# TensorE goes over constants at six places of a fused Mamba-2 and FFN kernel

**Profile.** One profiled execution on the slowest core, in us unless ns is written; L12 is line 12 of the kernel. 1 busy time (PEld: TensorE's weight loads), 2 busy tenths in 40 slices (PEclk: granted clock), 3 DMA queues, 4 the chain that ended last, 5 costly groups with the idle time before them and its releaser, 6 DMA issues.

```text
span 928.4 us, 16398 instructions
## 1 busy us (share of the span) xinstructions
PE 858.1 (92%) x5512; PEld 742.8 (80%) x5512; DVE 698.9 (75%) x1588; ACT 554.3 (60%) x1014; POOL 71.4 (8%) x105
## 2 busy tenths in 40 slices
PE   4669798899999999999999999999999999999997
PEld 3448677787898888887888789888888788888886
DVE  6776878787879688886878787877879687857453
ACT  4844687458735776548735775559636774566232
POOL 2110000200020000200020000200020000100000
PEclk9897989899999999999999999999999999999999
DMA  4421440015101420023001420133001410130010
GB/s 144 132 76 39 128 124 24 12 58 161 35 24 68 121 85 23 25 75 139 34 23 68 126 79 23 45 90 128 11 23 69 150 57 12 58 104 1 1 35 12
DMA packets 37578, 61.32 MB, mean 66 GB/s; under 512 B 3264, under 2 KB 25888, under 8 KB 37536
## 3 DMA queue, kind: packets, MB, share of 16 engines
q1 hardware_dynamic: 37104, 60.76, 20.5%
q10 hardware_dynamic: 432, 0.03, 0.0%
HBM read 51.94 MB, written 4.64 MB: 61 GB/s over the span
## 4 chain that ended last, share of the span: by engine, by line
PE 65%; DVE 10%; DMA 9%; issue 7%; ACT 5%; POOL 3%; SPq 1%; DVEq 0%; POOLq 0%; ACTq 0%
DMA dec<-spread 7%; PE gate_bank L540 5%; PE up_bank L540 5%; PE up_bank L542 5%; PE up_bank L541 5%; PE gate_bank L542 5%; PE gate_bank L541 5%; PE mixer L540 5%; PE down L540 4%; PE down L541 4%; PE down L542 4%; PE mixer L541 4%; PE mixer L542 4%; PE mixer L607 3%; ACT dec L770 2%
## 5 line engine op out<-in xcount | busy, mean ns | idle before, releaser
L540 PE MATMUL down<-wd_hi,in_hi 128*128 128x256 f32 x512 | 144.1, 282 | 0.7 <-DVE in_lo L1068 0.7
L541 PE MATMUL down<-wd_lo,in_hi 128*128 128x256 f32 x512 | 142.9, 279 | 0.0
L542 PE MATMUL down<-wd_hi,in_lo 128*128 128x256 f32 x512 | 142.6, 278 | 0.0
L937 DVE SCALAR_TENSOR_TENSOR xbc<-mixer,chan,xbc 128x510 f32<-128x510 f32 (+1 forms) x162 | 111.1, 686 | 25.2 <-ACT xbc L738 24.3
L540 PE MATMUL gate_bank<-hT_hi,wg_hi 128*128 128x512 f32 (+1 forms) x288 | 113.2, 393 | 11.4 <-ACT act_sb L803 11.4
L789 ACT ACTIVATE in_hi<-act_sb 128x512 fp32r<-128x512 f32 (+1 forms) x144 | 83.0, 576 | 64.1 <-PE down L542 53.0
L1082 DVE SCALAR_TENSOR_TENSOR act_sb<-up_bank,act_sb 128x512 f32<-128x512 f32 (+1 forms) x144 | 90.6, 629 | 39.9 <-PE up_bank L542 20.0
L1068 DVE TENSOR_TENSOR in_lo<-act_sb,in_hi 128x512 fp32r<-128x512 f32 (+1 forms) x144 | 90.2, 627 | 40.2 <-ACT in_hi L789 39.7
L540 PE MATMUL up_bank<-hT_hi,wu_hi 128*128 128x512 f32 (+1 forms) x288 | 107.0, 371 | 5.6 <-DVE act_sb L1082 5.6
L803 ACT ACTIVATE act_sb<-gate_bank 128x512 f32<-128x512 f32 (+1 forms) x144 | 79.0, 549 | 50.4 <-PE gate_bank L542 49.8
L542 PE MATMUL up_bank<-hT_hi,wu_lo 128*128 128x512 f32 (+1 forms) x288 | 107.0, 371 | 0.0
(11 more groups left out here) (183 smaller groups left out, 1868.5 us busy)
## 6 DMA issues: line engine op xcount, KB each, us to landing
low<-spread SPq DMA_DIRECT2D x32, 512.0 KB, 3.8
dec<-spread SPq DMA_DIRECT2D x32, 512.0 KB, 6.1
state_decay<-spread SPq DMA_DIRECT2D x32, 128.0 KB, 7.4
xbc<-in_u_t_dram SPq DMA_DIRECT2D x7, 512.0 KB, 3.7
h_sb<-in_u_dram SPq DMA_DIRECT2D x7, 512.0 KB, 3.8
h_res<-h_sb SPq DMA_DIRECT2D x7, 512.0 KB, 2.9
out_dram<-h_res SPq DMA_DIRECT2D x7, 512.0 KB, 2.9
scales<-in_ffn_s_dram SPq DMA_DIRECT2D x24, 128.0 KB, 2.2
```

The costliest lines, as they stand in the source:

```text
L540: nc.tensor.matmul(dst, lh, rh, start=first, stop=False, skip_group_check=True)
L541: nc.tensor.matmul(dst, lh, rl, start=False, stop=False, skip_group_check=True)
L542: return nc.tensor.matmul(dst, ll, rh, start=False, stop=last, skip_group_check=True)
L937: ins = stt(acc[:, :, d:], src[:, :, 0:SEQ - d], chan[:, c:c + 1], acc[:, :, d:], ALU.mult, ALU.add)
```

**Timings so far.**

| | before |
|---|---|
| median of 3 runs | 926.2 us (924.76 to 927.67) |
| profiled execution, its own time | 930.15 us |
| its span | 928.4 us |
| TensorE busy (matmul) | 858.1 us, 92% |
| VectorE busy | 698.9 us, 75% |
| ScalarE busy | 554.3 us, 60% |
| granted TensorE clock, mean | 0.978 of full speed |

**Reference program.**

```python
zxbcdt = u @ W_in                       # z, xBC, dt
xBC = silu(causal_conv4(xBC))           # x, B, C
dt = softplus(dt + dt_bias); A = -exp(A_log)
y = ssd(x * dt, A * dt, B, C) + x * D   # state-space scan
y = y * silu(z)
y = y * rsqrt(mean(y**2) + EPS) * norm_scale
x = layernorm(u + y @ W_out)
Wg, Wu, Wd = (lut[codes] * scales for gate, up, down)
h = gelu(x @ Wg.T) * (x @ Wu.T)
out = layernorm(x + h @ Wd.T)
```

**Change tried.** A helper `go_over` issues matmuls of 512 columns with constants on both sides (the negated identity and a piece of `win_hi`) into a bank that the next real instruction overwrites (`start=True`). `IDLE` gives their number at six places. In group -1 there are 26 before the transposes `XT0`, 15 before `S0` and 4 before the FFN's transposes `F1`. In group 0 there are 7 before `x4`, 15 before weight chunk 18 and 14 before `F1`. Some waits change their order: the wait for the bank now stands ahead of `go_over`, and the wait for the data behind it. In `prep` the wait for the bank is `wt_lo`, which ScalarE raises with each low part taken out.

```diff
+IDLE = {FIRST: {"XT0": 26, "S0": 15, "F1": 4}, 0: {"x4": 7, 18: 15, "F1": 14}}
...
+            def go_over(b, g, item):
+
+                if isinstance(g, int):
+                    for _ in range(IDLE.get(g, {}).get(item, 0)):
+                        nc.tensor.matmul(b[:, :], minus_i, win_hi[:, 0, B0 - 2 * P:B0 + 2 * P], start=True, stop=True,
+                                         skip_group_check=True)
...
+                    use, c0 = name, (X0 if kind == "x" else 0) + i * P
+                    wait_bank(pe, use, g)
+                    go_over(bank(g, use), g, name)
                     if name == "x4":
                         wait(pe, uT_l, g, 2)
                         wait_bank(pe, "dt", g)
-                    use, c0 = name, (X0 if kind == "x" else 0) + i * P
-                    wait_bank(pe, use, g)
...
                     wait_bank(pe, use, g)
+                    go_over(bank(g, use), g, use)
                     wait(pe, xbc_ok, g, 6)
...
                     wait_bank(pe, name, g)
+                    go_over(bank(g, name), g, name)
                     wait(pe, sq_sum, g, i + 1)
...
                 if kind == "F1":
-                    wait(pe, h_ok, f, tiles(f))
                     if kind_of(f) == "first":
 
                         pe.wait_ge(wt_lo.sem, BESIDE_FIRST)
                     else:
                         wait(pe, gelu_ok, f - 1, NF)
                         wait(pe, inter_ok, f - 1, NF)
+                    go_over(GB, f, "F1")
+                    wait(pe, h_ok, f, tiles(f))
...
                     b = chunk_bank(c)
+                    if c >= 4:
+
+                        pe.wait_ge(wt_lo.sem, c - 3 if c < BESIDE_FIRST else c)
+                    go_over(b, g, c)
                     pe.wait_ge(valued.sem, c + 1)
-                    if c >= 4:
-
-                        pe.wait_ge(wt_lo.sem, c - 3 if c < BESIDE_FIRST else c)
                     nc.tensor.matmul(b[:, :], ident[:, :], chunk_out(c), start=True, stop=False, skip_group_check=True)
```

More of the change, by code:

```diff
@@ L684, in prep @@
                     b = chunk_bank(c)
-                    pe.wait_ge(valued.sem, c + 1)
                     if c >= 4:
                         pe.wait_ge(wt_lo.sem, c - 3 if c < BESIDE_FIRST else c)
+                    go_over(b, g, c)
+                    pe.wait_ge(valued.sem, c + 1)
                     nc.tensor.matmul(b[:, :], ident[:, :], chunk_out(c), start=True, stop=False, skip_group_check=True)
```

**Predicted.** A full clock was to pay only where TensorE sets the pace behind the gap. Terms -4.0 (`x4`), -2.4 (`F1`), -0.2 (`S0`) and +3.3 (chunk 18) sum to -3.3 us: 922.9 us, range 919.0 to 926.6.

**After the run.** Change in run time: -0.33%.

| | before | after |
|---|---|---|
| median on the same chips, 15 runs each | 928.31 us (924.51 to 930.53) | 924.95 us (922.26 to 927.84) |
| ratio after to before | | 0.9967, 95% interval 0.9953 to 0.9981 |
| profiled execution, its own time | 930.15 us | 922.26 us |
| its span | 928.4 us | 920.5 us |
| TensorE busy (matmul) | 858.1 us | 866.0 us |

The kernel became 0.33% faster, some 3.1 us (1.8 to 4.4 by the interval). The two profiled spans lie 7.9 us apart, more than the kernels do: the execution profiled before took 1.8 us more than the median of its kernel, the one profiled after 2.7 us less. So no saving is read off the two spans; they are compared stage by stage.

A forecast was written before the change was run, and what follows sets the result against it.

The forecast's parts named there:

- `x4` of group 0, -4.0 forecast: At `x4` of group 0 TensorE sets the pace; VectorE comes forward 4.2 us, less 0.2 us of overrun: minus 4.0 us.
- 0.2 us of overrun: At `x4` of group 0 the constants overrun by 0.2 us, taken off VectorE's gain of some 4.2 us.
- `F1` of group 0, -2.4 forecast: At `F1` of group 0 TensorE goes on without a gap after 5 us at 0.50 clock: minus 2.4 us.
- Chunk 18, +3.3 forecast: At chunk 18 of group 0 the 15 constants fill no gap, standing behind the bank wait: plus 3.3 us on the path.
- its first step: At chunk 18 the constants begin cold after the gap, 0.43 us each, about 6.2 us until the clock is up.
- The second step: Chunk, unit and down behind chunk 18's constants take about 3 us less than they did at 0.50 clock.
- `S0`, -0.2 forecast: At `S0` of the first group VectorE waits only 0.15 us for TensorE: minus 0.2 us.
- `XT0`, 0: At `XT0` of the first group ScalarE and VectorE set the pace with the decay, so counted as 0.

**Why the prediction was right in sign and sum, and where its terms were off.**

The main cause of the outcome: filled gaps at `x4` and `F1` of group 0 keep TensorE at its full clock and bring 5.6 us, and fifteen constants ahead of weight chunk 18, which lie behind the wait that makes the gap and not inside it, take 2.7 us of that back. `S0` adds a net 0.4 us, and `XT0` nothing that can be seen. The forecast was 922.9 us for 926.2 us, -3.3 us; measured were 924.95 us for 928.31 us, ratio 0.9967 (0.9953 to 0.9981), -3.1 us. That the sum fits so closely is in part luck: by the stages `x4` and `F1` brought 0.8 us less than forecast, and chunk 18, which cost 0.6 us less, and `S0`, which kept 0.2 us more, made up for it.

- **`x4` of group 0, -4.0 forecast.** TensorE was said to set the pace there, with VectorE coming forward by 4.2 us. With these constants and the four before `F1` as the only ones, the kernel was 3.9 us faster (ratio 0.9958, 0.9946 to 0.9970). Over four traces with them and four without, the stage from `x4` to the sums `A` is 3.7 us shorter, and over 10 us behind `x4` the granted clock is 1.00 in the changed kernel, where it was 0.51 before. The 0.2 us of overrun charged to this place did not come: in the changed kernel the constants end 0.33 us before the data, and in the two kernels without the constants of `S0`, where they run right up to the data, `x4` began 7.81 and 7.83 us after `S1`, as without constants (7.78 to 7.82).

- **`F1` of group 0, -2.4 forecast.** With these fourteen alone the kernel was faster by 3.4 us, with an interval from 1.6 to 5.3. The traces are sharper: the stage from `F1` to the first FFN unit behind it took 6.34 us in all four traces with them and 7.89 to 8.47 us in the four without, a gain of 1.9 us. The mechanism is as forecast, the size half a microsecond smaller: the forecast was taken from the trace before, where the stage was longest; there the half clock lasted 4.9 us behind the start of `F1`, in the three other traces without these constants 3.4 to 4.5 us.

- **Chunk 18, +3.3 forecast.** The bank of the chunk was not free until ScalarE had taken the low part of chunk 17 out of it, and the changed order puts the constants behind that wait. In the changed kernel the gap of 3.69 us stands in front of them, and they push the chunk's work back by 4.9 us. With these fifteen alone the kernel was 2.7 us slower (ratio 1.0029, 1.0012 to 1.0047). The term was too large because its first step was: it had the fifteen at 0.43 us each, about 6.2 us, until the clock came up as late as in the trace before (6.1 us after the gap). In the changed kernel the clock came up 2.9 us after the gap, and they took 5.06 us. The second step was too large as well: the work from the chunk to `Y0` took 3.29 us in both kernels with the fifteen and 4.60 to 6.19 us in the six without, on average 2.2 us more and not 3, as the half clock did not last as long there in every trace.

- **`S0`, -0.2 forecast, and `XT0`, 0.** With only these two in place the kernel took 927.6 us beside 926.98 (ratio 1.0009, 0.9994 to 1.0023): no gain can be seen, and a small cost is not ruled out. By the traces TensorE does gain 2.0 us between `S0` and `S1`, the next such piece, and then gives 1.6 us of it back before `x4`. The larger part of that is a load: ScalarE waits 0.35 to 1.74 us for the next group's input in the three traces with these constants, and not at all in the trace before. The load is asked for in a fixed order behind weight values that VectorE makes, and VectorE is busy for 10.2 to 10.8 of the 12 us from 50 to 62 us there. The rest is not shown; ahead of the load ScalarE waits 1.1 us for a chunk's values from VectorE, where it waited 0.2 us before. At `XT0` the constants even overran, so that the transposes started at 38.4 to 39.0 us, where they start at 37.4 to 37.6 us without them (in the four traces in which ScalarE makes the decay at the same time); the next VectorE instruction that waits for the decay came at 41.5 to 41.7 us with them and 41.4 to 41.9 us without, so the lost microsecond was not seen there.

Left open: the changed order of the waits was not tried without any constants; stage by stage it shows no cost of its own where a place has none. Whether the 41 constants of `XT0` and `S0` cost a little or nothing is inside the noise: with all constants but the fifteen of chunk 18 the kernel was 3.8 us faster than before (2.0 to 5.6), with those of `x4` and `F1` alone 4.7 us (3.5 to 5.9). Beside the 3.1 us of the changed kernel, leaving out the fifteen thus brought only 0.7 us where 2 to 3.3 us were expected, with an interval that reaches to 2.5 us; the 2.7 us rest on the kernel with these fifteen alone and on the stage from `XT0` to `Y0`.

What the trace shows of the price of a matmul can be set beside a page. In the kernel before, behind `x4`, a matmul of 512 columns followed the one before by 0.43 us at half clock and 0.23 us at full clock. The Trainium skill's page "TensorE: Matmul & The Clock Gate", section "Wait — 56ns, not 53.3ns?", has 426.7 ns and 215.7 ns from start to start for back-to-back matmuls of that size; by this trace the first agrees, and for the second the measured 0.23 us stands.

**What to carry to other kernels.**

Constants that keep TensorE's clock up belong after every wait that guards the bank they write, and that same wait must not be the one that ends the gap: look in the trace for what ended it, and if it was the bank, use a bank that is free earlier (not tried here) or leave the place out. In this kernel a full clock was worth something only where TensorE ended the next wait; behind `S0` it won 2.0 us, and 1.6 us of them went to waits for a load and for VectorE. The kernel with the constants of `x4` and `F1` alone gained 4.7 us (3.5 to 5.9), where all six places gained 3.1 us (1.8 to 4.4). When two profiled spans differ by more than the medians do, compare stages over several traces instead of the spans.

**What the runs showed of the hardware that was not expected.**

The same gap does not always lower the clock. Ahead of chunk 18, TensorE was idle for 3.97 us in the kernel before, and the clock stood at 0.50 for 6.1 us behind it. In the kernel with the constants of `F1` of group 0 alone it was idle for 3.64 us at that place, with nothing to fill it, and the clock stayed full. The stages of that kernel, in the gap and behind it:

```profile
112.00:115.00 3.00, 0.00 (x0) 0.00 (x0) 0.92 (x4) 2.68 (x9) 0.00 (x0) 1.00 1.04 330
115.00:117.00 2.00, 1.70 (x8) 1.19 (x9) 2.00 (x3) 1.97 (x3) 0.00 (x0) 1.00 0.18 37
117.00:119.00 2.00, 1.76 (x15) 1.56 (x14) 1.54 (x4) 1.98 (x4) 0.00 (x0) 1.00 0.22 70
```

And in the kernel with the constants of chunk 18 alone the clock was still nearly full when they began at 115.48 us, and fell while TensorE was running them without a break:

```profile
115.00:117.00 2.00, 1.52 (x6) 1.29 (x7) 1.95 (x3) 1.97 (x3) 0.00 (x0) 0.94 0.26 55
117.00:119.00 2.00, 2.00 (x6) 1.54 (x6) 1.54 (x4) 1.98 (x4) 0.00 (x0) 0.50 0.21 66
119.00:121.00 2.00, 2.00 (x7) 1.46 (x6) 1.27 (x2) 0.92 (x1) 0.00 (x0) 0.70 0.00 0
```

So the fall can come after the gap is over, and starting work does not prevent it. This is why a stage without its constants varied from trace to trace (31.6 to 33.7 us behind `x4`, 7.9 to 8.5 us behind `F1`) and with them did not (28.77 to 28.79, and 6.34 four times): behind `x4` the half clock lasted 6.8 us in the two traces of 31.6 us, 10.2 us in the one of 32.9 and 11.2 us in the one of 33.7. The Trainium skill's page "TensorE: Matmul & The Clock Gate", section "What's actually happening", says of the start of a kernel that the number of slow matmuls differs from run to run of one kernel, and advises against fitting a model to one count. These traces show the like behind a gap in the middle: none to 6.1 us at half clock behind gaps of 3.5 to 4.0 us at this one place, in the six kernels without its constants.
